# A graph layer in one program: rows normalised between evictions, a compare in four parts, eight row buffers at the end

## The chip, the core and the metric

The kernel runs on one core of a Trainium2 chip. The time is the device time of one execution in microseconds (us); lower is better. Engines: TensorE (PE; its weight loads are listed as PEld), VectorE (DVE), ScalarE (ACT), GpSimd (POOL) and SyncE (SP). Names with a q (SPq, POOLq, ACTq) are the queues on which an engine issues DMA transfers.

## What is computed

Four layers over 6250 nodes with 256 features and 206250 edges, each with a residual and a layer norm in front:

```python
# x: (6250, 256); src, dst, type: (206250,)
h = layernorm(x)
t = einsum('ni,rio->rno', h, W)             # 16 relations, 256 x 256 each
x = x + segment_sum(t[type, src] * w1, dst) # 1. typed messages
h = layernorm(x)
x = x + h + chosen_rows(ffn(h) * score)     # 2. upper half of the nodes by score
h = layernorm(x)
side = segment_sum(w0 * h[src], dst)
x = x + leaky(h*side @ W2.T + b2) + leaky((h+side) @ W1.T + b1)   # 3.
h = layernorm(x)
x = x + top2_of_8_experts(h)                # 4. hidden size 512 per expert
```

## The kernel before

The nodes lie in 49 blocks of 128 rows. All matmuls that matter here are in float32. Each engine has its own program; they meet through semaphores that count up, and a wait names the count it needs. The program goes through these parts in order of time:

**First part** (60 to 895 us). For each block b: SyncE loads x (`load_x`), VectorE takes statistics (`bn_stats`, `bn_aggr`), ScalarE the square root (`std_a`), VectorE the reciprocal and the normalised rows `h` (`norm_block`, L831; L843 writes `h`). TensorE transposes `h` into a PSUM bank (`transpose_a`), ScalarE copies that to `hT` (`copy_hT`), and TensorE multiplies it with all 16 relation matrices, in eight chunks of 512 columns over four PSUM banks, four matmuls of 128x512 a chunk (`table_block_pe`, L1838). Even chunks are evicted by VectorE (`evict`, L851), odd ones by ScalarE (L1674), into one of two buffers; ScalarE then issues the write of 2 MB to the table in DRAM (L1679). TensorE's order is: transpose block b+1, multiply block b. VectorE's and ScalarE's is: everything for the norm of the next block, then the evictions of one block, or the other way round; either way the norm of block b+2 starts after the last eviction of block b. `xa` and `hT` have two places, `h` and the statistics one.

**Second part** (910 to 3100 us), one step per block, 49 steps. GpSimd gathers the table's rows for 3 slots of 11 x 128 edges with one indirect DMA per 128 edges (L664, 33 a step); TensorE sums them with one-hot matrices that VectorE builds (L1871, L915). Beside that, the edges of a block are sorted into 51 buckets by source block, for layer 3: `rank_begin` (L979) subtracts the block's base (L986) and compares the 36 edge tiles of the block with the 51 bucket numbers (L991, bfloat16, 128 x 1836). `rank_split` (L997) then works through the four parts k of 9 tiles, between matmuls of TensorE (`rank_tiles` L1882, `table_tiles` L1905): L1011, L1016, L1020 (twice) and L1025. `add_window` (L919) adds a slot's sums (L925). In `step0` (L1081) the order on VectorE is split 0, window 1, split 1, window 2, split 2, the block's node sums, split 3, its norm, window 0 of the next step, `rank_begin` of the next step. Layer 2's hidden and output matmuls (L1944, L1953) of the block before run in the same steps.

**Third part** (3330 to 5290 us): layer 3 and the router of layer 4, with rows of earlier tiles already going through the experts. Each node's row is written twice into `sorted_d`, a DRAM array with a region for each expert.

**End** (5280 us on): the last 20 of the 106 tiles of 128 sorted rows, numbers 86 to 105. Per tile j: SyncE loads its rows (`end_rows`, L572, DMA at L577) and both weight matrices of its expert (`end_weights`, L580, 512 KB each, eight buffers); TensorE transposes the rows (`end_turn`, L2140), ScalarE copies (`end_turned`, L1779), TensorE multiplies (`end_hidden`, L2111), ScalarE applies relu and bias (L1787), TensorE multiplies again (`end_output`, L2118), VectorE scales with the gate (`end_result`, L1504), and GpSimd adds the rows to `out` by an indirect DMA (`add_result`, L723), which waits for the one before to land. VectorE also copies the bias (L1488) and, in `tile_gate` (L1490), the gate and the node numbers out of the tile's rows (L1496, L1497). VectorE's order is result j-1, bias j, gate j; TensorE's is turn j, hidden j-1, output j-2. The rows have two places, `tok[0]` and `tok[1]`:

```python
wait(sp, r_tr, j - 1)      # tile j-2 transposed
wait(sp, r_gate, j - 1)    # tile j-2's gate copied
sp.dma_start(tok[j % 2], sorted_d[bass.ds(at_row, P), :]).then_inc(r_in[j % 2], 16)
```

Before the rows of tile 91, the last full lists have to be filled up with pad rows (GpSimd, L762), and SyncE waits for these.

Of the kernel before, what the change touches and what calls it, by code (L numbers as in the profile page):

```python
# [12 lines left out]
P = 128  # L13
# [52 lines left out]
FULL_BY_LAST, FULL_AT_END, WEIGHT_BUFS = 2 * BLOCKS - 9, 2 * BLOCKS - 7, 8  # L66
# [6 lines left out]
def gnn_kernel(nc, x, edge_ints, dst_lanes, src_lanes, norm0, norm1_lanes, wrel, wr, br, w1, b1, w2, b2,  # L73
# [9 lines left out]
    with ctx:  # L83
# [201 lines left out]
        in_last, below_end = (stage4(EXPERTS * 2 * BLOCKS).rearrange("p (e n) -> p e n", e=EXPERTS) for _ in range(2))  # L285
        picked = sb("picked", [P, 3, BUCKETS], I32)
# [139 lines left out]
        def _(sp):  # L426
# [145 lines left out]
            def end_rows(j):  # L572

                at_row = tile_register(sp, row_sp, 1, j, SPARE_ROW)
                wait(sp, r_tr, j - 1)
                wait(sp, r_gate, j - 1)
                sp.dma_start(tok[j % 2], sorted_d[bass.ds(at_row, P), :]).then_inc(r_in[j % 2], 16)  # L577
                hold(sp)
# [37 lines left out]
            for j in range(FULL_AT_END, TILES):  # L616
                end_rows(j)
                if j + 1 < TILES:
                    end_weights(j + 1)
# [149 lines left out]
        def _(dve):  # L769
# [61 lines left out]
            def norm_block(b, q, times):  # L831

# [4 lines left out]
                dve.bn_aggr(mv[:, 0, :], st6[:, 0, :]).then_inc(a_mv, 1)  # L837
                dve.wait_ge(a_std, b + 1)
# [140 lines left out]
            def rank_begin(i):  # L979

                if isinstance(i, int) and i == 0:
# [6 lines left out]
                dve.wait_ge(t_cl, i + 1)  # L988

                wait(dve, t_rank, SPLITS * i)  # L990
                dve.tensor_tensor(in_bucket[:, :, :], iota_b[:, :].unsqueeze(1).broadcast_to([P, VISIT, BUCKETS]),  # L991
                                  in_block.unsqueeze(2).broadcast_to([P, VISIT, BUCKETS]),
                                  ALU.is_equal).then_inc(t_oh, 1)
                dve.wait_ge(t_oh, i + 1)
                return first

            def rank_split(i, k, first):  # L997
# [3 lines left out]
                dve.wait_ge(t_rank, m + 1)  # L1001
                if k + 1 < SPLITS:
# [67 lines left out]
            def block0(b):  # L1070
                first = rank_begin(b)
                for k in range(SPLITS):
                    rank_split(b, k, first)
# [7 lines left out]
            def step0(i):  # L1081
# [4 lines left out]
                for s in range(1, SLOTS):  # L1086
                    add_window(i, s)
# [11 lines left out]
                if more:  # L1099
# [3 lines left out]
                    rank_begin(i + 1)  # L1103
                if nodes:
                    node_route(i - 1)
# [4 lines left out]
            def first0():  # L1110
# [5 lines left out]
                rank_begin(0)  # L1116
                step0(0)
# [372 lines left out]
            def tile_gate(j, q, times):  # L1490
# [5 lines left out]
                dve.tensor_copy(gate_t[q], tok[q][:, bass.ds(GATES_AT + e, 1)])  # L1496
                dve.tensor_copy(node_t[q], tok[q][:, NODE_AT:ROW].bitcast(I32)).then_inc(r_gate, 1)  # L1497
# [8 lines left out]
            def tile_work(node, pair, e):  # L1506

                for q in range(2):
                    if e == 2 + q:
                        tile_bias(2 * pair + q, q)  # L1510
                    if e == 3 + q:
                        tile_gate(2 * pair + q, q, pair)
# [96 lines left out]
            def end_tile(j):  # L1609
                tile_bias(j, j % 2)  # L1610
                tile_gate(j, j % 2, j // 2)
# [42 lines left out]
        def _(act):  # L1654
# [32 lines left out]
            std_a(2)  # L1687
            copy_hT(2, 0)
            evict(1, 1, 0)
            with act.Fori(1, BLOCKS // 2) as j:  # L1690
                std_a(2 * j + 1)
                copy_hT(2 * j + 1, 1)
                evict(2 * j, 0, j)
                std_a(2 * j + 2)
                copy_hT(2 * j + 2, 0)
                evict(2 * j + 1, 1, j)
            evict(BLOCKS - 1, 0, BLOCKS // 2)
# [119 lines left out]
        def _(pe):  # L1817
# [64 lines left out]
            def rank_tiles(i, k):  # L1882
                m = SPLITS * i + k

                pe.wait_ge(t_oh, i + 1)
# [217 lines left out]
            def turn_tokens(j, q, times, bank):  # L2103
# [150 lines left out]
```

## Time and profile before

| | |
|---|---|
| median of 3 runs | 5527.09 us (5499.11 to 5537.53) |
| the profiled execution's own time | 5499.23 us |
| its span in the profile | 5497.4 us |
| TensorE busy | 4827.3 us, 88% |
| VectorE busy | 3492.0 us, 64% |
| GpSimd busy | 3105.4 us, 56% |
| ScalarE busy | 967.8 us, 18% |
| mean granted TensorE clock | 0.919 |

Busy shares are means over parts with different limits, so each part is read alone. The granted clock is the share of full speed that TensorE was given, with two levels, 1.2 and 2.4 GHz. GpSimd's busy time holds the issuing of its indirect DMAs; the transfers themselves run on the DMA engines.

### The profile page before, as it was taken

What the parts mean: (1) busy time and instruction counts of PE and PEld (TensorE: products, weight loads), DVE (VectorE), ACT (ScalarE), POOL (GpSimd) and SP (SyncE); (2) the same over time, 40 slices, a digit from 0 to 9 for tenths busy, and PEclk for the clock granted to TensorE, in tenths of its full rate; (3) what the DMA queues carried; (4) which work ended last, traced back from release to release, by engine and by line L of the source; (5) the groups of instructions that cost most, each with busy time, mean ns of one, the idle gap of its engine ahead of it and who ended that gap; (6) DMA issues with size and microseconds to landing.
All of it is one profiled execution on the core that took longest, in us unless ns stands there. A gap on an engine that the chain in (4) does not pass through costs nothing. (4 is left out here: it accounts for less than half of the span.)

```text
span 5497.4 us, 103797 instructions
## 1 busy us (share of the span) xinstructions
PE 4827.3 (88%) x33120; PEld 4188.9 (76%) x33120; DVE 3492.0 (64%) x11434; ACT 967.8 (18%) x2154; POOL 3105.4 (56%) x3023
## 2 busy tenths in 40 slices
PE   6888886889999989999999718899999999999975
PEld 2333333888888888888888608899999999999965
DVE  3222223677676766667766467788888888888840
ACT  1111110011111111111111101122222222222221
POOL 0000002777777777777777207667777777777721
PEclk9999997899899898889888859899999999999986
DMA  3333333333333333333333243355555555555554
GB/s 149 128 124 132 126 130 133 103 106 108 105 107 106 106 105 106 105 105 108 106 105 105 73 133 114 101 164 152 161 162 152 171 152 165 158 153 171 151 146 109
DMA packets 376991, 699.92 MB, mean 127 GB/s; under 512 B 103400, under 2 KB 249584, under 8 KB 370128
## 3 DMA queue, kind: packets, MB, share of 16 engines
q0 software_dynamic: 154416, 394.55, 25.8%
q1 hardware_dynamic: 201328, 188.78, 11.2%
q10 hardware_dynamic: 21168, 115.61, 5.4%
q8 instruction: 40, 0.66, 0.1%
q14 instruction: 39, 0.32, 0.0%
HBM read 536.78 MB, written 156.86 MB: 126 GB/s over the span
## 5 line engine op out<-in xcount | busy, mean ns | idle before, releaser
L664 POOL DMA_INDIRECT ring<-table,idx x1617 | 1665.8, 1030 | 1350.1 <-DVE idx L899 862.9
L734 POOL DMA_INDIRECT arena<-table,far_idx x1176 | 1156.7, 984 | 659.1 <-issue 337.5
L1871 PE MATMUL ps_seg<-onehot,ring 128*128 128x64 f32 x6468 | 860.1, 300 | 74.0 <-DMA ring<-table,idx 73.8
L1871 PEld LDWEIGHTS ps_seg<-onehot,ring 128*128 128x128 f32 x6468 | 855.3, 217 | 78.7 <-issue 39.7
L2069 PE MATMUL ps_y<-arena 128*128 128x128 f32 x4704 | 603.4, 279 | 32.4 <-DVE ring L1419 18.4
L2057 PE MATMUL ps_y<-ring,acc 128*128 128x128 f32 x4900 | 612.8, 275 | 0.0
L2069 PEld LDWEIGHTS ps_y<-arena 128*128 128x128 f32 x4704 | 566.6, 195 | 35.6 <-issue 19.2
L2057 PEld LDWEIGHTS ps_y<-ring,acc 128*128 128x128 f32 x4900 | 584.0, 192 | 2.2
L1838 PE MATMUL ps_seg<-arena,hT 128*128 128x512 f32 x1176 | 542.8, 613 | 0.0
L1910 PEld LDWEIGHTS ps_y<-arena 128*128 128x128 f32 x3528 | 429.6, 196 | 107.6 <-DVE arena L1025 92.8
L1910 PE MATMUL ps_y<-arena 128*128 128x102 f32 x3528 | 439.0, 280 | 69.5 <-DVE arena L1025 69.5
L851 DVE COPY arena<-ps_seg 128x512 f32<-128x512 f32 x196 | 135.6, 692 | 535.2 <-PE ps_seg L1838 535.2
L2043 PE MATMUL ps_seg<-arena 128*128 128x128 f32 x2646 | 372.2, 280 | 92.8 <-DVE arena L1383 92.8
L1838 PEld LDWEIGHTS ps_seg<-arena,hT 128*128 128x128 f32 x1176 | 229.2, 199 | 272.2 <-issue 272.2
L2043 PEld LDWEIGHTS ps_seg<-arena 128*128 128x128 f32 x2646 | 333.8, 193 | 112.2 <-issue 108.5
L1378 DVE TENSOR_SCALAR arena<-iota_w,pair,pair_w 128x128 f32<-128x128 f32 x1323 | 395.3, 362 | 0.0
L915 DVE TENSOR_SCALAR onehot<-iota_w,drel,ewt 128x64 f32<-128x64 f32 x1617 | 376.2, 332 | 13.6
L1730 ACT ACTIVATE ring<-ps_seg 128x384 f32<-128x384 f32 (+1 forms) x392 | 209.2, 534 | 787.3 <-PE ps_seg L2043 787.3
L1383 DVE TENSOR_SCALAR arena<-iota_w,pair,pair_w 128x128 f32<-128x128 f32 x1176 | 342.3, 360 | 0.0
L723 POOL DMA_INDIRECT out_x<-w_sb x106 | 171.5, 1618 | 274.2 <-DVE w_sb L1504 189.6
L1703 ACT ACT_TABLE_LOAD x48 | 61.6, 1283 | 1357.7 <-DVE mv L959 1357.7
L1894 PE MATMUL ps_seg<-arena,ones_bf 128*128 128x459 bf16 (+8 forms) x1764 | 240.5, 284 | 43.7 <-DVE arena L1011 32.2
(320 smaller groups left out, 6402.2 us busy)
## 6 DMA issues: line engine op xcount, KB each, us to landing
table<-arena ACTq DMA_DIRECT2D x49, 2048.0 KB, 6.6
w_sb<-in_ew SPq DMA_DIRECT2D x86, 512.0 KB, 6.0
onehot<-in_ew SPq DMA_DIRECT2D x86, 512.0 KB
ring<-table,idx POOLq DMA_INDIRECT x1617
arena<-in_ew SPq DMA_DIRECT2D x40, 512.0 KB, 5.5
arena<-table,far_idx POOLq DMA_INDIRECT x1176
w_sb<-sorted_d SPq DMA_DIRECT2D x106, 132.5 KB, 5.1
xa<-in_x SPq DMA_DIRECT2D x49, 128.0 KB, 5.2
```

The source lines that it names most:

```text
L664: pool.indirect_dma_start(ring[:, s, t, :], None, table0, bass.IndirectOffsetOnAxis(ap=idx[:, s, t:t + 1], axis=0)).then_inc(l0["rows"][s] ...
L734: pool.indirect_dma_start(far_rows[:, n, :], None, table1, bass.IndirectOffsetOnAxis(ap=far_idx[:, n:n + 1], axis=0)).then_inc(x_rows[c // ...
L915: ins = dve.tensor_scalar(onehot[:, s, t, :], iota_w[:, 0:WIN], drel[:, s, t:t + 1], ewt[:, s, t:t + 1], ALU.is_equal, ALU.mult)
L1378: dve.tensor_scalar(side_src[buf][:, j, :], iota_w[:, :], pair[:, 1, b0 + j:b0 + j + 1], pair_w[:, b0 + j:b0 + j + 1], ALU.is_equal, ALU.mult)
L1383: ins = dve.tensor_scalar(far_to[buf][:, j, :], iota_w[:, :], pair[:, 1, b:b + 1], pair_w[:, b:b + 1], ALU.is_equal, ALU.mult)
L1838: ins = pe.matmul(t_banks[c % 4][:, :], hT[:, q, k * P:(k + 1) * P], wrel_sb[:, k, c * CH:(c + 1) * CH], start=(k == 0), stop=(k == KD - 1))
L1871: ins = pe.matmul(ps_sum[s][:, k * WIN:(k + 1) * WIN], ring[:, s, t, k * P:(k + 1) * P], onehot[:, s, t, :], start=(t == 0), stop=(t == TG ...
L1894: pe.matmul(ps_rank[:, d * BUCKETS:end], ones_bf[:, :], tiles(0, SPLIT + 1 - d), start=(d == 1), stop=False, skip_group_check=True)
L1910: ins = pe.matmul(ps_tab[:, 0:2 * BUCKETS], at_rank[k % 2][:, t, :], fields[k % 2][:, t, :, :].rearrange("p a b -> p (a b)"), start=(k == ...
L2043: ins = pe.matmul(ps_edge[c % 2][:, j * P:(j + 1) * P], side_dst[c % ONEHOT_BUFS][:, j, :], side_src[c % ONEHOT_BUFS][:, j, :], start=True ...
L2057: ins = pe.matmul(ps_side[:, k * P:(k + 1) * P], rows, edge_sum[c % 2][:, j * P:(j + 1) * P], start=False, stop=(b == BUCKETS - 1), skip_g ...
L2069: ins = pe.matmul(ps_side[:, k * P:(k + 1) * P], far_rows[:, FETCH * c + j, k * P:(k + 1) * P], far_to[c % ONEHOT_BUFS][:, j, :], start=(c ...
```

## The change

In three places.

*First part.* `norm_block` is cut in two, `row_stats` and `row_norm`. The statistics of block b+2 stand behind VectorE's eviction of chunk 2 of block b, reciprocal and `h` behind that of chunk 4; ScalarE's square root stands in front of its eviction of chunk 3. TensorE's order is as before. The last two blocks have nothing to prepare and leave the loop.

*Second part.* The compare is made in four parts of 9 tiles (`rank_compare`). Parts 0 and 1 follow `rank_begin`, parts 2 and 3 stand in front of `add_window` 1 and 2 of the step itself. `t_oh` counts each part.

*End.* The tiles' rows have eight places of their own (`end_tok`), so that a load waits for the tile eight back; it also waits that the load two tiles back has landed. Rows come first in the last loop: rows 91, then rows j and weights j for j from 92.

```diff
+        end_tok = [stage4(ROW) for _ in range(ROW_BUFS)]
...
                 at_row = tile_register(sp, row_sp, 1, j, SPARE_ROW)
-                wait(sp, r_tr, j - 1)
-                wait(sp, r_gate, j - 1)
-                sp.dma_start(tok[j % 2], sorted_d[bass.ds(at_row, P), :]).then_inc(r_in[j % 2], 16)
+                if j - ROW_BUFS >= IN_LOOP:
+                    sp.wait_ge(r_tr, j - ROW_BUFS + 1)
+                    sp.wait_ge(r_gate, j - ROW_BUFS + 1)
+                sp.wait_ge(r_in[j % 2], 16 * (j // 2))
+                sp.dma_start(end_tok[(j - IN_LOOP) % ROW_BUFS], sorted_d[bass.ds(at_row, P), :]
+                             ).then_inc(r_in[j % 2], 16)
...
-            for j in range(FULL_AT_END, TILES):
+            end_rows(FULL_AT_END)
+            for j in range(FULL_AT_END + 1, TILES):
                 end_rows(j)
-                if j + 1 < TILES:
-                    end_weights(j + 1)
+                end_weights(j)
...
-            def table_block(b, q, times):
+            def table_block(b, q, times, more=True):
                 for c in range(0, T_CHUNKS, 2):
                     evict(b, q, times, c)
+                    if more and c == 2:
+                        row_stats(b + 2, q, times + 1)
+                    if more and c == 4:
+                        row_norm(b + 2, q)
...
             table_block(0, 0, 0)
-            norm_block(2, 0, 1)
             table_block(1, 1, 0)
-            with dve.Fori(1, BLOCKS // 2) as j:
-                norm_block(2 * j + 1, 1, j)
+            with dve.Fori(1, BLOCKS // 2 - 1) as j:
                 table_block(2 * j, 0, j)
-                norm_block(2 * j + 2, 0, j + 1)
                 table_block(2 * j + 1, 1, j)
-            table_block(BLOCKS - 1, 0, BLOCKS // 2)
+            table_block(BLOCKS - 3, 0, BLOCKS // 2 - 1)
+            table_block(BLOCKS - 2, 1, BLOCKS // 2 - 1, more=False)
+            table_block(BLOCKS - 1, 0, BLOCKS // 2, more=False)
...
-
-                wait(dve, t_rank, SPLITS * i)
-                dve.tensor_tensor(in_bucket[:, :, :], iota_b[:, :].unsqueeze(1).broadcast_to([P, VISIT, BUCKETS]),
-                                  in_block.unsqueeze(2).broadcast_to([P, VISIT, BUCKETS]),
+                return first
+
+            def rank_compare(i, k):
+
+                tiles = slice(SPLIT * k, SPLIT * (k + 1))
+                wait(dve, t_rank, SPLITS * (i - 1) + k + 1)
+                dve.tensor_tensor(in_bucket[:, tiles, :], iota_b[:, :].unsqueeze(1).broadcast_to([P, SPLIT, BUCKETS]),
+                                  in_block[:, tiles].unsqueeze(2).broadcast_to([P, SPLIT, BUCKETS]),
                                   ALU.is_equal).then_inc(t_oh, 1)
-                dve.wait_ge(t_oh, i + 1)
-                return first
...
                 for s in range(1, SLOTS):
+                    rank_compare(i, s + 1)
                     add_window(i, s)
...
                     rank_begin(i + 1)
+                    rank_compare(i + 1, 0)
+                    rank_compare(i + 1, 1)
...
-            def evict(b, q, times):
+            def evict(b, q, times, more=True):
                 for c in range(1, T_CHUNKS, 2):
+                    if more and c == 3:
+                        std_a(b + 2)
                     act.wait_ge(a_ch, T_CHUNKS * b + c + 1)
...
-                pe.wait_ge(t_oh, i + 1)
+                pe.wait_ge(t_oh, m + 1)
```

## Rows read from the trace of the kernel before

**Rows 1.** Table of stretches: start:end, length, busy us (instructions) per engine, granted clock, DMA share, GB/s

```profile
60.00:895.00 835.00, 704.88 (x1636) 306.97 (x1634) 186.67 (x391) 147.12 (x287) 0.00 (x0) 0.97 0.32 129
950.00:3090.00 2140.00, 1965.06 (x14621) 1816.87 (x14620) 1480.18 (x3879) 253.96 (x563) 1635.59 (x1588) 0.90 0.38 105
3600.00:5250.00 1650.00, 1650.00 (x13642) 1602.34 (x13641) 1367.13 (x5484) 448.55 (x1024) 1169.54 (x1133) 1.00 0.54 159
5327.50:5489.50 162.00, 99.02 (x422) 87.75 (x422) 14.39 (x65) 24.07 (x79) 26.61 (x18) 0.71 0.46 118
```

**Rows 2.** TensorE's waits, 64 to 892 us: for whom, us in total, times, longest

```profile
PE ps_t L1823 <- DVE h L843: 126.9, 47, 3.0
```

**Rows 3.** Timeline at two borders: start, us, engine, line, [idle before <- releaser]

```profile
515.13 0.41 DVE L843 TENSOR_SCALAR h<-xa,mv,rstd 128x256 f32<-128x256 f32 x1
515.60 0.44 PE L1823 MATMUL ps_t<-ident,h 128*128 128x128 f32 x2 [2.52 <-DVE h L843]
...
515.88 5.32 PE L1838 MATMUL ps_seg<-arena,hT 128*128 128x512 f32 x12
...
532.68 0.43 PE L1823 MATMUL ps_t<-ident,h 128*128 128x128 f32 x2 [2.90 <-DVE h L843]
```

**Rows 4.** Line L1838, fourth bank: ns min/median/max, first and last start us

```profile
L1838 PE MATMUL ps_h<-arena,hT x392: 592/592/593, 53.6 to 891.2; 128*128 128x512 f32 x196
```

**Rows 5.** Table of stretches, two of 20 us in the first part

```profile
600.00:620.00 20.00, 17.27 (x35) 7.57 (x36) 3.93 (x9) 3.07 (x6) 0.00 (x0) 0.84 0.28 111
...
660.00:680.00 20.00, 17.10 (x43) 7.43 (x42) 4.55 (x9) 3.32 (x7) 0.00 (x0) 1.00 0.29 114
```

**Rows 6.** Line L664, all gathers of the second part

```profile
L664 POOL DMA_INDIRECT ring<-table,idx x1617: 942/946/2640, 910.9 to 3069.1; - x180
```

**Rows 7.** Timeline of a step of the second part, GpSimd and VectorE

```profile
2011.68 0.62 DVE L1011 TENSOR_TENSOR arena<-ps_seg,arena 128x459 f32<-128x459 f32 x1
...
2035.54 0.94 POOL L664 DMA_INDIRECT ring<-table,idx  x1 [0.30 <-issue]
...
2036.53 2.07 DVE L991 TENSOR_TENSOR arena<-iota_b,arena 128x1836 bf16<-128x1836 bf16 x1
2036.78 2.63 POOL L664 DMA_INDIRECT ring<-table,idx  x1 [0.30 <-issue]
```

**Rows 8.** Table of stretches, three steps each, at lower and at full clock

```profile
2843.00:2980.00 137.00, 127.39 (x913) 118.59 (x912) 92.58 (x243) 16.32 (x36) 105.92 (x103) 0.86 0.37 105
2550.00:2670.00 120.00, 110.20 (x912) 101.52 (x910) 93.04 (x247) 16.26 (x36) 92.58 (x91) 1.00 0.38 107
```

**Rows 9.** Timeline of the same step: who waits for whom

```profile
2008.33 0.29 DVE L925 TENSOR_TENSOR acc<-acc,ps_seg 128x128 f32 x1 [0.86 <-PE ps_seg L1871]
...
2018.09 0.29 DVE L925 TENSOR_TENSOR acc<-acc,ps_seg 128x128 f32 x1 [2.64 <-PE ps_seg L1871]
...
2025.57 2.25 PE L1910 MATMUL ps_y<-arena 128*128 128x102 f32 x18 [1.57 <-DVE arena L1025]
```

**Rows 10.** Timeline of the end, one tile's ring

```profile
5447.61 0.48 DVE L1504 TENSOR_SCALAR w_sb<-ps_y,w_sb 128x256 f32<-128x256 f32 x1 [8.84 <-PE ps_y L2118]
...
5449.27 0.34 SPq L577 DMA_DIRECT2D w_sb<-sorted_d  x1
...
5451.47 0.66 PE L1823 MATMUL ps_seg<-ident,w_sb 128*128 128x128 f32 x2 [3.90 <-DMA w_sb<-sorted_d]
...
5457.86 0.48 DVE L1504 TENSOR_SCALAR w_sb<-ps_y,w_sb 128x256 f32<-128x256 f32 x1 [8.79 <-PE ps_y L2118]
```

**Rows 11.** Timeline of the end: rows of tile 91, scatter-adds of tiles 89, 104, 105

```profile
5327.52 0.35 SPq L577 DMA_DIRECT2D w_sb<-sorted_d  x1
...
5336.81 1.55 POOL L723 DMA_INDIRECT out_x<-w_sb  x1 [7.59 <-DVE w_sb L1504]
...
5484.75 1.55 POOL L723 DMA_INDIRECT out_x<-w_sb  x1 [2.98 <-DMA out_x<-w_sb]
...
5489.35 1.56 POOL L723 DMA_INDIRECT out_x<-w_sb  x1 [3.05 <-DMA out_x<-w_sb]
```

More of the change, by code:

```diff
@@ L65 @@
 LIST_STEPS, END_STEPS, PAD_STEPS = 17, 3, 8
-FULL_BY_LAST, FULL_AT_END, WEIGHT_BUFS = 2 * BLOCKS - 9, 2 * BLOCKS - 7, 8
+FULL_BY_LAST, FULL_AT_END, WEIGHT_BUFS, ROW_BUFS = 2 * BLOCKS - 9, 2 * BLOCKS - 7, 8, 8
 assert max(n for _, n in CHUNKS) <= CHUNK and GATHERED == NCH * FETCH and NCH % ONEHOT_BUFS == 0
@@ L831, in norm_block, with row_stats @@
             def norm_block(b, q, times):
+                row_stats(b, q, times)
+                row_norm(b, q)
+            def row_stats(b, q, times):
                 dve.wait_ge(a_x[q], 16 * times + 16)
@@ L837, in norm_block, with row_norm @@
                 dve.bn_aggr(mv[:, 0, :], st6[:, 0, :]).then_inc(a_mv, 1)
+            def row_norm(b, q):
                 dve.wait_ge(a_std, b + 1)
@@ L1001, in rank_split @@
                 dve.wait_ge(t_rank, m + 1)
+                dve.wait_ge(t_oh, m + 1)
                 if k + 1 < SPLITS:
@@ L1072, in block0 @@
                 for k in range(SPLITS):
+                    rank_compare(b, k)
+                for k in range(SPLITS):
                     rank_split(b, k, first)
@@ L1116, in first0 @@
                 rank_begin(0)
+                rank_compare(0, 0)
+                rank_compare(0, 1)
                 step0(0)
@@ L1488, in tile_bias, with tile_gate @@
                 dve.tensor_copy(bt1[q], eb1_sb[:, bass.ds(e * EC, EC)]).then_inc(r_bias, 1)
-            def tile_gate(j, q, times):
+            def tile_gate(j, q, times, rows):
                 e = tile_expert(j)
@@ L1495, in tile_gate @@
                 hold(dve)
-                dve.tensor_copy(gate_t[q], tok[q][:, bass.ds(GATES_AT + e, 1)])
-                dve.tensor_copy(node_t[q], tok[q][:, NODE_AT:ROW].bitcast(I32)).then_inc(r_gate, 1)
+                dve.tensor_copy(gate_t[q], rows[:, bass.ds(GATES_AT + e, 1)])
+                dve.tensor_copy(node_t[q], rows[:, NODE_AT:ROW].bitcast(I32)).then_inc(r_gate, 1)
             def take_result(j, q, banks):
@@ L1511, in tile_work @@
                     if e == 3 + q:
-                        tile_gate(2 * pair + q, q, pair)
+                        tile_gate(2 * pair + q, q, pair, tok[q])
                 if e == 6:
@@ L1610, in end_tile @@
                 tile_bias(j, j % 2)
-                tile_gate(j, j % 2, j // 2)
+                tile_gate(j, j % 2, j // 2, end_tok[(j - IN_LOOP) % ROW_BUFS])
             def end_result(j):
@@ L1686, in _ @@
             evict(0, 0, 0)
-            std_a(2)
             copy_hT(2, 0)
             evict(1, 1, 0)
-            with act.Fori(1, BLOCKS // 2) as j:
-                std_a(2 * j + 1)
+            with act.Fori(1, BLOCKS // 2 - 1) as j:
                 copy_hT(2 * j + 1, 1)
                 evict(2 * j, 0, j)
-                std_a(2 * j + 2)
                 copy_hT(2 * j + 2, 0)
                 evict(2 * j + 1, 1, j)
-            evict(BLOCKS - 1, 0, BLOCKS // 2)
+            copy_hT(BLOCKS - 2, 1)
+            evict(BLOCKS - 3, 0, BLOCKS // 2 - 1)
+            copy_hT(BLOCKS - 1, 0)
+            evict(BLOCKS - 2, 1, BLOCKS // 2 - 1, more=False)
+            evict(BLOCKS - 1, 0, BLOCKS // 2, more=False)
             act.wait_ge(s_c, 16 * N_CONSTS)
@@ L2101, in step1, with turn_tokens @@
                     sum_edges(tile, NCH - 1)
-            def turn_tokens(j, q, times, bank):
+            def turn_tokens(j, q, times, rows, bank):
                 pe.wait_ge(r_in[q], 16 * (times + 1))
-                transpose_block(tok[q], bank[:, 0:D], r_tr)
+                transpose_block(rows, bank[:, 0:D], r_tr)
             def tile_hidden(j, q, weights, bank):
@@ L2129, in tile_work @@
                         wait(pe, r_tT, j)
-                        turn_tokens(j, q, pair, turned)
+                        turn_tokens(j, q, pair, tok[q], turned)
                     if e == 4 + 2 * q:
@@ L2141, in end_turn @@
                 pe.wait_ge(r_tT, j - 1)
-                turn_tokens(j, j % 2, j // 2, END_BANKS[j % 2][0])
+                turn_tokens(j, j % 2, j // 2, end_tok[(j - IN_LOOP) % ROW_BUFS], END_BANKS[j % 2][0])
             def end_hidden(j):
```

## Prediction, on record before the run

> **What bounds the kernel now.** I read the table of stretches first [rows 1]. It splits the span into parts with different limits. In the first part (60 to 895 us) TensorE is busy 705 of 835 us; in the second (950 to 3090) 1965 of 2140; from 3600 to 5250 it is busy all the time at full clock, and nothing in the change touches that; in the last 162 us it is busy 99 us at a mean clock of 0.71.
>
> *First part.* The list of waits of TensorE [rows 2] holds one line alone: 126.9 us in 47 waits, all for VectorE's normalised rows `h`. The timeline at a block's border [rows 3] shows why: VectorE normalises the next block after its last eviction of this one, and ScalarE's square root comes after its own, so TensorE stands 2.52 and 2.90 us before it can transpose. Border to border is 532.68 - 515.60 = 17.08 us. By the first and the last matmul into the fourth bank [rows 4], (891.2 - 53.6 - 8.1) / 48 = 17.28 us is the mean, where 8.1 is 19 matmuls of 0.43 us. The 0.43 is (532.68 - 2.90 - 515.88) / 32, nearly. Mean and border differ because the clock falls at times: 0.84 granted in one 20 us stretch, 1.00 in a later one with the same work [rows 5].
>
> *Second part.* Here one has to look at GpSimd, though it is busy only 76%. Its gathers run from 910.9 to 3069.1 us, 1617 of them [rows 6]: 2158.2 / 1616 = 1.336 us each, 44.1 us for the 33 of a step. Undisturbed they start 1.24 us apart (0.94 busy and 0.30 of issue) [rows 7], and in front of none does it stand long for another engine: the median duration is 0.946, and in the timeline each has the same 0.30 in front. So this part runs at GpSimd's pace, 33 x 1.25 = 41.3 us a step plus what stretches single gathers. What stretches them most is in the same rows: the compare L991 runs from 2036.53 to 2038.60, and the gather that starts at 2036.78 takes 2.63 us instead of 0.94, ending 0.81 us after the compare does. I followed five steps in the timeline and found one gather of 2.14 to 2.64 us at the compare in each; 2640 ns is the longest of all 1617 [rows 6].
>
> TensorE is close behind. Three steps with its clock at 1.00 took 120 us, three with 0.86 took 137 us, for 912 and 913 matmuls [rows 8]: 40.0 and 45.7 us a step, one below and one above GpSimd's 44.1. It has small waits of its own for VectorE's chain, 1.57 us in front of L1910 [rows 9].
>
> *End.* A tile takes 5457.86 - 5447.61 = 10.25 us [rows 10], and the rows show a ring: result of one tile taken (5447.61), gate copied, the row load issued on SyncE (5449.27), rows there and transposed at 5451.47 after a wait of 3.90 us on TensorE, hidden and output matmuls, next result. It is closed by `end_rows`, which waits for the gate copy of the tile before last. The last two tiles, whose rows are all there, come 4.60 us apart [rows 11], and there the wait is for the scatter-add before.
>
> **The change, part by part.**
>
> *First part.* Statistics and square root of block b+2 go between the evictions of chunks 2, 3 and 4 of block b, so `h` is ready some 5 us before TensorE asks. It removes the wait; it adds no instruction. In the middle, VectorE's evictions are 2.7 us apart and each added piece is under 0.7 us (0.41 for `h` [rows 3]); with four banks a late eviction has three chunks of 1.7 us to spare. The load of x for block b+2 is issued when `h` of block b is made, as before two blocks ahead of its use. TensorE waits neither for the copy of the transpose of b+2 (it is needed a block later) nor for the table's DMA. New period: 17.08 less 2.90 of wait and 0.17 of drain (a matmul lasts 0.59 and the next starts after 0.43) = 14.0 us. Over 48 blocks 48 x (17.28 - 14.0) = **-157 us**. Of that, 47 x (2.70 + 0.17) = 135 is the wait and its drain, and about 23 the clock: a clock of 0.97 over 835 us [rows 1] is 50 us at 1.2 GHz, which does 25 us of work. That the clock stays up when TensorE never stands is what 3600 to 5250 shows, 1.00 in 1650 us [rows 1]. Bounds: 133 (no clock gain) to 160.
>
> The clock's part is where page and trace differ. The clock is 0.84 in 600 to 620 us [rows 5] with no wait in the whole part over 3.0 us [rows 2]. The Trainium skill, TensorE: Matmul & The Clock Gate, section "HAM oscillation", lays such falls to waits longer than any here. By that the falls are not the waits' doing and would stay, and the first part would give 135 in place of 157.
>
> *Second part.* The compare of 36 tiles x 51 (1836 elements, 2.07 us) becomes four of 459 elements. L1011 has the same 459 elements and takes 0.62 [rows 7]; a quarter of 2.07 is 0.52. I take 0.62, so VectorE does 4 x 0.62 = 2.5 for 2.07. The first two follow `rank_begin`. The gather starting 0.25 us after the compare still waits, but to 2037.15 and not 2038.60: 2.63 - 1.45 = 1.18 us. The second falls inside that gather, which by its end pattern (0.81 us after the release) is no longer to be held. The third and fourth stand in front of `add_window`, behind L1025; a gather held by L1025 is let go there and the next comes 1.25 us later, when the piece is over. So I take 1.45 saved a step, at most 48 x 1.45 = 70 us. If every piece held a gather for all its 0.62, 2.5 would stand for 1.69 and the part would lose 39. The third and fourth have cover on VectorE: it waits 0.86 and 2.64 us for TensorE at these two places [rows 9], and 0.62 fits in both. Nothing is queued behind them that TensorE waits for, so TensorE's own chain stays.
>
> But GpSimd's gain counts only as far as TensorE keeps up, and at 42.6 us a step it lies between its 40.0 and 45.7. Halves of each make 42.9. I take 43.1 with these sides, that is 48 x (44.1 - 43.1) = 48, less a longer tail after the last gather: **-45 us**. Bounds: -70, and +77 if TensorE stays at 45.7 throughout (48 x 1.6).
>
> This term, too, has a page against it. Rows first: the gather ends 0.81 us after the compare [rows 7]. The Trainium skill, SBUF — State Buffer, section "Who interferes with whom", says of `tensor_tensor` that it takes only the reading side of the shared ports, and infers that descriptor generation needs the writing side. By that the long gather is not the compare's doing, and the second part gives 0 in place of 45.
>
> *End.* Rows go to eight places and wait only for the tile eight back, so the ring above opens. SyncE no longer waits for r_gate at tile 91 (row load at 5327.52 [rows 11], held by a gate copy that waited for a scatter-add); it waits for the pad rows alone and starts some 2 us sooner. Result 89 then goes out by about 5334.5 instead of 5336.81. Sixteen scatters follow until tile 105. Bounds for one: 4.6 us [rows 11], and 6.3 if TensorE's clock stays as low as now (99 us busy for 15.8 tiles [rows 1]). TensorE has about 4.4 us a tile at full clock, and the weights (1 MB a tile, some 0.46 x 10.3 = 4.7 us of the DMA engines' time [rows 1], which is partly queueing) press on the scatters until the eight buffers hold the last tiles. I take 5.1: 5334.5 + 16 x 5.1 = 5416 against 5489.35, **-73 us**. Bounds 54 and 81.
>
> *Sum.* 157 + 45 + 73 = 275 below the profiled execution's 5499.2 (span 5497.4 and 1.8 around it): 5224. The median of the three runs is 28 above that execution, and the second part's play between two clocks is the likely place of such a spread. Since my 45 is already a mean over that play, I carry half of the 28: **5237 us**.
>
> **The rivals.**
>
> *The clock's falls stay in the first part* (the page's rule above). For it: the falls come at irregular distances. Against: 1.00 where TensorE never stands. 5237 + 23 = 5260.
>
> *The compare does not hold the gathers* (the other page's rule), or its four pieces hold them as long as one. For it: that the compare is the cause rests on the times in rows 7 alone. Against: that end was the same in all five steps I followed. 5237 + 45 = 5282.
>
> *TensorE takes over the second part at its lower clock.* Three steps in a row at 0.86 [rows 8] show that this can hold for a while. If it does for all steps, the part takes 48 x 45.7 and the kernel 5237 + 45 + 77 = 5359. Against: steps at 1.00 return in the trace.
>
> *Slower than before: the dense first part is granted 1.2 GHz.* Where matmuls run at that level each costs 0.43 us more; 32 of them are 13.7 a block. From 275 / 13.7 = 20 of the 48 blocks on it would eat every gain, and for all 48 the time is 5237 + 658 = 5895. Against: 1650 us of dense work at 1.00.
>
> *The change does not do what it says*, by a wait I overlook in the first part (`h` still late) : 5237 + 157 = 5394.
>
> **How the numbers follow.** Forecast 0.69, with its own range 5185 to 5290; clock's falls stay 0.09; no gain in the second part 0.10; TensorE at the lower clock throughout 0.08; `h` still late 0.03; slower 0.01. The low end takes all best bounds: 5499 - 160 - 70 - 81 = 5188. The high end 5300 takes in the first two rivals and a part of the third, and leaves 0.1 to 0.15 above. One per cent is 55 us, about what a measurement of this kernel can tell from none. All cases but the last are over 1% faster, and between them lie mixtures with little chance: faster 0.97, same 0.02, slower 0.01.
>
> **What would show it.** First part: the wait for `h` gone from TensorE's list, 14.0 us from transpose to transpose, clock 1.00, the part ending near 734 us. If the wait is gone and the clock still dips, the page was right. Second part: compares of 0.62 us and no gather above about 1.7 us; gathers 42.6 us a step if GpSimd sets the pace; if its issue gaps grow beyond 0.30 or it waits for row numbers, TensorE has taken over. End: row loads issued in a run, TensorE's wait for them gone, scatters 4.6 to 6 us apart. I am wrong if the part from 3100 to 5290 changes its length, if the scatter-adds slow below the weights' traffic to over 7 us, or if the second part grows.

## The result, and the profile after

The changed kernel takes 5218.59 us (median of 4 runs, 5216.68 to 5223.26) against 5522.96 us (5499.11 to 5537.53): a ratio of 0.9461, interval 0.9439 to 0.9482. The forecast was 5237 us in a range of 5185 to 5300. In a second series the ratio was 0.9467 (0.943 to 0.9503).

The terms of the forecast were made against one profiled execution, so they are compared in the same way: 5499.2 us before, 5216.7 us after, 282.5 us less. Four places cut both traces into the same pieces.

| piece | before, us | after, us | change | predicted |
|---|---|---|---|---|
| start to the first gather | 910.9 | 752.2 | -158.7 | -157 |
| first to last gather | 2158.2 | 2107.2 | -51.0 | -45, tail included |
| last gather to the row load of tile 91 | 2258.4 | 2247.8 | -10.6 | -2 |
| row load of tile 91 to the last scatter-add | 161.8 | 99.7 | -62.1 | -71 |
| last scatter-add to the end | 9.9 | 9.8 | 0 | 0 |

First the table of stretches of the kernel after: start:end, length, busy us (instructions) of TensorE's matmuls and weight loads, VectorE, ScalarE and GpSimd, granted clock, DMA share, GB/s. It answers [rows 1].

```profile
60.00:734.00 674.00, 672.94 (x1638) 301.09 (x1636) 181.28 (x387) 147.45 (x287) 0.00 (x0) 1.00 0.38 158
790.00:2930.00 2140.00, 1943.87 (x14761) 1791.00 (x14759) 1501.07 (x4104) 266.04 (x588) 1586.83 (x1588) 0.92 0.38 107
3350.00:5050.00 1700.00, 1695.95 (x13985) 1645.87 (x13984) 1398.01 (x5617) 461.18 (x1052) 1192.52 (x1156) 1.00 0.54 159
5105.00:5170.00 65.00, 48.24 (x278) 42.88 (x278) 7.93 (x38) 13.22 (x46) 15.65 (x11) 0.87 0.92 278
5170.00:5208.00 38.00, 23.57 (x145) 20.47 (x144) 7.51 (x31) 9.38 (x33) 13.59 (x9) 0.96 0.26 32
```

In the first part TensorE now does its 1638 matmuls in 672.94 busy us of 674 with the clock at 1.00; its list of waits is empty for this stretch, where [rows 2] held 126.9 us. The timeline from one border to the next (start, us, engine, line, [idle before <- releaser]) answers [rows 3]:

```profile
300.42 0.38 PE L1850 MATMUL ps_t<-ident,h 128*128 128x128 f32 x2
300.64 5.32 PE L1865 MATMUL ps_seg<-arena,hT 128*128 128x512 f32 x12
...
307.40 0.29 ACT L1682 ACTIVATE std<-mv,eps_c 128x1 f32<-128x1 f32 x1 [2.39 <-DVE mv L845]
...
310.04 0.15 DVE L850 RECIPROCAL rstd<-std 128x1 f32<-128x1 f32 x1
...
314.38 0.38 PE L1850 MATMUL ps_t<-ident,h 128*128 128x128 f32 x2
```

From transpose to transpose it is 13.96 us (14.0 predicted), and the square root and the reciprocal are done in the middle of the block. The fourth bank's line ends at 732.4 us (near 734 predicted), and the gathers' line, which answers [rows 6], starts 158.7 us earlier than before:

```profile
L1865 PE MATMUL ps_h<-arena,hT x392: 592/592/593, 54.6 to 732.4; 128*128 128x512 f32 x196
...
L668 POOL DMA_INDIRECT ring<-table,idx x1617: 942/947/1707, 752.2 to 2859.4; - x180
...
L1009 DVE TENSOR_TENSOR arena<-iota_b,arena x196: 626/631/654, 781.1 to 2868.6; 128x459 bf16<-128x459 bf16 x196
```

The three numbers after the count are the shortest, median and longest in ns. The compares take 0.631 us, and no gather takes more than 1.71 us where the longest was 2.64. The page's groups of instructions give the gathers' busy time in all, before the bar's end, and then the idle time before them: 1665.8 us before, 1615.8 after. That is 50.0 of the 51.0 us.

```profile
L668 POOL DMA_INDIRECT ring<-table,idx x1617 | 1615.8, 999 | 1189.8 <-DVE idx L913 698.3
```

At the end the scatter-adds follow one another while each waits only for the one before (timeline, answering [rows 11]). The first eight are 6.3 to 7.4 us apart, the last eight 4.4 to 5.0:

```profile
5107.16 1.48 SPq L580 DMA_DIRECT2D ring<-sorted_d  x2
...
5137.83 1.56 POOL L727 DMA_INDIRECT out_x<-w_sb  x1 [5.30 <-DMA out_x<-w_sb]
5145.22 1.56 POOL L727 DMA_INDIRECT out_x<-w_sb  x1 [5.83 <-DMA out_x<-w_sb]
...
5184.06 1.56 POOL L727 DMA_INDIRECT out_x<-w_sb  x1 [2.94 <-DMA out_x<-w_sb]
5188.59 1.56 POOL L727 DMA_INDIRECT out_x<-w_sb  x1 [2.98 <-DMA out_x<-w_sb]
...
5206.86 1.56 POOL L727 DMA_INDIRECT out_x<-w_sb  x1 [2.81 <-DMA out_x<-w_sb]
```

### The profile page after: what moved, and what is told of

Same layout as the page of the kernel before. It is cut to its first block and busy times, and to the rows that moved or that the text cites. A ratio compares the mean times of both kernels' runs of the same rounds, so it can differ in the third digit from the quotient of the medians.

```text
span 5214.9 us, 104136 instructions
## 1 busy us (share of the span) xinstructions
PE 4717.3 (90%) x33120; PEld 4106.5 (79%) x33120; DVE 3487.9 (67%) x11581; ACT 966.2 (19%) x2154; POOL 3055.6 (59%) x3023
## 3 DMA queue, kind: packets, MB, share of 16 engines
q1 hardware_dynamic: 201328, 188.78, 11.8%
## 5 line engine op out<-in xcount | busy, mean ns | idle before, releaser
L668 POOL DMA_INDIRECT ring<-table,idx x1617 | 1615.8, 999 | 1189.8 <-DVE idx L913 698.3
L1898 PE MATMUL ps_seg<-onehot,ring 128*128 128x64 f32 x6468 | 837.7, 295 | 88.2 <-DMA ring<-table,idx 87.7
L1898 PEld LDWEIGHTS ps_seg<-onehot,ring 128*128 128x128 f32 x6468 | 831.8, 212 | 94.6 <-issue 52.7
L1865 PE MATMUL ps_seg<-arena,hT 128*128 128x512 f32 x1176 | 522.7, 594 | 0.0
L727 POOL DMA_INDIRECT out_x<-w_sb x106 | 171.3, 1616 | 209.2 <-DVE w_sb L1528 72.3
```

The lines of the kernel that those rows point to most:

```text
L668: pool.indirect_dma_start(ring[:, s, t, :], None, table0, bass.IndirectOffsetOnAxis(ap=idx[:, s, t:t + 1], axis=0)).then_inc(l0["rows"][s] ...
L1865: ins = pe.matmul(t_banks[c % 4][:, :], hT[:, q, k * P:(k + 1) * P], wrel_sb[:, k, c * CH:(c + 1) * CH], start=(k == 0), stop=(k == KD - 1))
L1898: ins = pe.matmul(ps_sum[s][:, k * WIN:(k + 1) * WIN], ring[:, s, t, k * P:(k + 1) * P], onehot[:, s, t, :], start=(t == 0), stop=(t == TG ...
```

## The experiments

Three kernels hold one part of the change each; a ratio is always against the kernel before, run beside it.

**First part alone.** The edits to `norm_block`, `table_block` and `evict` of the change, nothing else.

> The kernel before with the first part of the change alone. Theory: TensorE's wait for the normalised rows and the falls of its clock go together, both with nothing given back later: the part ends at 734 us and the whole time falls by 157 us, to a ratio of 0.971 to 0.972. Rival: the later parts meet the earlier finish with a wait of their own (the gathers of the second part start earlier, but the second part is no shorter or longer for another phase of TensorE's clock), and less than 140 or more than 175 us arrive.

Measured: 5340.35 us against 5506.59, ratio 0.9695 (0.9666 to 0.9723). First gather at 752.0 us, as in the whole change. The gain is 168 us by the ratio for the 157 expected, with 157 inside the interval. In the profiled execution, the second slowest of six (5360.98 us), the rest of the kernel did not stay as it was: its gathers took 2185.4 us for 2158.2, and GpSimd waited for row numbers 50.9 us beyond its longest wait (the first, for the whole first part), against 6.1 us before. Its list of waits (for whom, us in total, times, longest):

```profile
POOL ring L664 <- DVE idx L909: 748.4, 47, 697.5
```

The timeline in front of one of the longest of these waits (2319 to 2332 us):

```profile
2321.19 0.42 DVE L1075 TENSOR_TENSOR y<-ps_y,b_sb 128x256 f32<-128x256 f32 x1 [3.02 <-PE ps_y L1966]
...
2327.33 0.29 DVE L935 TENSOR_TENSOR acc<-acc,ps_seg 128x128 f32 x1 [0.87 <-PE ps_seg L1884]
...
2328.57 0.94 POOL L664 DMA_INDIRECT ring<-table,idx  x1 [4.50 <-DVE idx L909]
```

VectorE, which computes the row numbers (L909), had itself been standing for TensorE. So the second part has a spread of its own, whatever is changed ahead of it.

**Compare alone.** `rank_compare` in four pieces, nothing else.

> The kernel before with the compare in four parts alone. Theory (GpSimd sets the pace and the long compare stretched one gather a step): 1617 gathers in 2107 us instead of 2158, whole time 40 to 65 us less, ratio 0.988 to 0.993. Rival 1 (the compare does not hold the gathers): no gather time gained, ratio 0.998 to 1.002. Rival 2 (TensorE at its lower clock takes over): GpSimd stands for row numbers or free slots, time from no change up to 77 us more.

Measured: 5444.65 us, ratio 0.9891 (0.9857 to 0.9924). Gathers from 909.7 to 3016.1 us, 2106.4 in all and 51.8 less than before, the longest 1.709 us; their busy time 1615.1 us. All as expected.

**The compare whole, but with one operand in PSUM.** This tells whether the compare is what stretches the gather, and by what: the operation stays one piece of the same 1836 elements. The bucket numbers change their memory and, with it, their type (float32 for bfloat16).

```diff
+        iota_ps = ps_seg[1][:, CH // 2:CH // 2 + P]
...
+            dve.wait_ge(a_ev_s, 4 * BLOCKS + 2)
+            dve.tensor_copy(iota_ps, iota_w[:, :])
...
-                dve.tensor_tensor(in_bucket[:, :, :], iota_b[:, :].unsqueeze(1)
+                dve.tensor_tensor(in_bucket[:, :, :], iota_ps[:, 0:BUCKETS].unsqueeze(1)
```

> The kernel before with its compare in one piece of 2.07 us, but the 51 bucket numbers are read from PSUM instead of SBUF, so that one source is left in SBUF. Theory (what holds the gather is a VectorE instruction with both sources in SBUF): no gather near 2.6 us is left at the compare, 1.65 us a step less, the gathers take about 2080 us instead of 2158, and the time falls by 60 to 80 us if TensorE keeps up (ratio 0.985 to 0.989), more than the four parts bring. Rival (any VectorE instruction of that length, or its writes, hold the gather): gathers of 2.6 us stay and the time is that of before.

Measured: 5453.54 us, ratio 0.9895 (0.9859 to 0.9931). The compare takes the same 2.07 us, and the long gather at it is gone. By line, then its list of waits:

```profile
L992 DVE TENSOR_TENSOR arena<-ps_seg,arena x49: 2070/2071/2072, 940.2 to 3009.8; 128x1836 bf16<-128x1836 f32 x49
...
L665 POOL DMA_INDIRECT ring<-table,idx x1617: 940/946/1705, 911.4 to 3027.1; - x180
```

```profile
POOL ring L665 <- DVE idx L900: 898.9, 35, 856.6
POOL ring L665 <- issue: 482.2, 1582, 0.4
```

The gathers' busy time fell by 73.7 us (1665.8 to 1592.1), and of that 42.5 were left in the end, because GpSimd now waited 42.3 us for row numbers beyond the first wait (6.1 before). Two things follow. A compare whose two sources lie in SBUF holds a gather; with one in PSUM it doesn't. Counted over all 1617 gathers of each trace: in the kernel before, L991 was running 0.1 to 0.2 us into 49 of them, and all 49 were held; here L992 was running there in 94, and none was. The type is not what frees them, since L1025 of the kernel before, float32 with both sources in SBUF, holds gathers too (below). And GpSimd's gain counts only as far as the rest keeps up, as the prediction had feared; here that took 31 of the 74 us. I had expected gathers in 2080 us and 60 to 80 us off the whole time, more than the four parts bring. They took 2115.7, and by its ratio the kernel gained 58 us, where the four parts gained 60: no difference that these intervals can tell.

**The end alone.** `ROW_BUFS`, the loads and their places.

> The kernel before with the eight row places alone. Theory: the end is a matter of its own: from the load of tile 91's rows to the last scatter-add 100 us instead of 162, time 62 to 68 us less, ratio 0.987 to 0.989. Rival: part of the gain at the end hangs on the earlier parts of the change: less than 50 us.

Measured: 5446.06 us, ratio 0.9891 (0.9858 to 0.9925), 60 us for the 62 to 68 expected; from the row load of tile 91 to the last scatter-add 100.8 us for 100. The product of the three ratios, 0.9695 x 0.9891 x 0.9891, is 0.9485, and the whole change gave 0.9461 and 0.9467: the parts add up, with 10 to 13 us more together than the product gives, which is inside the intervals.

**The whole change without the compare.**

> The changed kernel with its compare in one piece again, as before. Theory (GpSimd's pace): gathers in 2158 us plus what GpSimd waits for TensorE (0 to 37 us in the runs so far), 51 to 75 us over the changed kernel: 5262 to 5286 us, ratio to the kernel before 0.956 to 0.961, and a wider spread of runs. Rival (the parts' gains overlap, so that the compare matters less once the rest is done): less than 40 us.

Measured: 5289.75 us against 5510.79, ratio 0.9592 (0.9555 to 0.963). Against 0.9467 that is 69 us for the compare, where alone it brought 60; the two agree within their intervals. In the profile the gathers took 2172.7 us for 2107.2 with it.

**The whole change again, beside the next runs.**

> The changed kernel once more, as the measure for the runs beside it. Expected 0.946 of the kernel before, as measured; gathers in 2107 us with no wait of GpSimd.

Measured: 5211.16 us (5209.74 to 5221.54), gathers' busy time 1617.7 us.

**Norm of block b+2 behind the last eviction, not between them.** This puts back a short wait of TensorE.

```diff
-                    if more and c == 2:
+                    if more and c == 6:
                         row_stats(b + 2, q, times + 1)
-                    if more and c == 4:
                         row_norm(b + 2, q)
...
-                    if more and c == 3:
+                    if more and c == 7:
                         std_a(b + 2)
```

> The changed kernel with the whole norm of block b+2 on VectorE behind the last eviction of block b, and the square root in front of ScalarE's last eviction: TensorE waits again, but by my reckoning 1.2 us a block instead of 2.7. Theory (the falls of the clock come with the waits): the first part ends 48 x 1.4 = 65 us later, at about 800 us, and the granted clock is below 1.00 again at places, up to 20 us more. Rival (the page: waits this short do not lower the clock, its falls have another cause): clock at 1.00 throughout or falls as irregular as before, no matter how long the wait is.

Measured: 5257.9 us in one run. Stretch, waits of TensorE, timeline at a border:

```profile
60.00:780.00 720.00, 682.29 (x1638) 297.21 (x1637) 184.75 (x382) 147.06 (x287) 0.00 (x0) 1.00 0.36 148
```

```profile
PE ps_t L1849 <- DVE h L854: 37.7, 47, 0.8
```

```profile
303.85 0.44 PE L1849 MATMUL ps_t<-ident,h 128*128 128x128 f32 x2 [0.81 <-DVE h L854]
```

The last matmul into the fourth bank starts at 780.4 us, 48.0 later than with no wait. The waits are 37.7 of that and 47 drains of 0.17 us another 8. The clock took nothing: it is 1.00 with waits of 0.8 us, where it had been 0.97 with waits of 2.5 to 3.0 us at the same place. I had expected a wait of 1.2 us and falls of the clock; both were wrong.

**PSUM operand in place of the four pieces, with the rest of the change.** If the held gathers are what is left, this should beat the change.

> First part and end of the change, and the compare in one piece with the bucket numbers from PSUM in place of the four parts. By the stretch of the gathers alone (138 us before, 88 with four parts, 64 with PSUM) it should gain 24 us on the changed kernel. Theory A, GpSimd alone sets the pace: 5195 us, 0.995 of the changed kernel. Theory B, TensorE takes over in places (GpSimd stood 32 us in the run with PSUM alone): what is gained in stretch is lost in waits of GpSimd, 0.998 to 1.004 of the changed kernel.

Measured: 5222.77 us, ratio 0.9501 (0.9451 to 0.9551), in runs of 5204.59, 5205.05, 5240.49 and 5242.96. The gathers of the profiled run, the fastest one, took 2089.9 us, 17 less than after. So less holding is worth something, but two of four runs lose more than that again: the median is 1.004 of the changed kernel's, the upper end of theory B. GpSimd's waits, by which theory B should show, could be looked at in the fastest run alone, where there were 0.6 us.

**The same, with the rank's second part ahead of the one-hots of the next step's slot 2.**

```diff
-                        prepare(i + 1, s)
+                        prepare_idx(i + 1, s)
+                        if s < SLOTS - 1:
+                            prepare_onehots(i + 1, s)
...
+                    if more and s == SLOTS - 1:
+                        prepare_onehots(i + 1, s)
```

> As the run before, and in each step VectorE works through part 2 of the ranking ahead of the one-hot matrices of the next step's slot 2 (2.5 us), which TensorE needs only a step later. Theory: TensorE's lower clock in the second part hangs on its two waits for that ranking (0.9 and 1.6 us close together); they shrink, the clock is over 0.96 in the part instead of 0.92, TensorE needs 40 us a step or less and never takes over, GpSimd's pace of 42.4 us a step rules: gathers in 2083 us, whole time 20 to 28 us below the changed kernel (5190 to 5200 us). Rival: the low clock has another cause; then clock and time stay as in the run before.

Measured: 5208.16 us (5202.5 to 5214.32), ratio 0.9459 (0.9422 to 0.9496). TensorE's wait for VectorE went as meant, from 63.6 us (the first line, the kernel before this edit) to 18.5 (the second):

```profile
PE ps_y L1930 <- DVE arena L1040: 63.6, 48, 1.6
```

```profile
PE ps_y L1940 <- DVE arena L1046: 18.5, 46, 0.7
```

TensorE was busy 1914 us of the 2040 from 800 to 2840 for 1861 before the edit, with its clock at 0.91 for 0.94; that compares the slowest of four runs with the fastest of four. The expected clock of over 0.96 did not come. Over the whole execution, the four runs were granted 0.931 to 0.934 and took 5202 to 5214 us; before the edit two runs granted 0.932 and 0.934 took 5243 and 5240. So the edit seems to make the same low clock cost less, though four runs of each don't show it: the intervals overlap. At 5208 against 5211 us this kernel can't be told from the changed one.

**Less of the weights at the end.** From tile 94 on only 16 columns of each weight matrix are loaded, which takes nearly all of that traffic away. The kernel leaves out the rest of these weights and computes with old ones, so its result is not the layer's.

```diff
+                w = slice(0, 16) if j >= IN_LOOP + WEIGHT_BUFS else slice(0, EHID)
+                v = slice(0, 16) if j >= IN_LOOP + WEIGHT_BUFS else slice(0, D)
```

> The changed kernel, but from tile 94 on only 16 columns of each weight matrix are loaded (the rest of the buffer keeps the weights of eight tiles before; this part of the computation is left out). Theory A (the weights' traffic delays the landing of the scatter-adds): scatter-adds 4.5 to 4.8 us apart from the start instead of 6.3 to 7.4 for the first eight, the whole time 12 to 16 us less. Theory B (TensorE's clock or the chain over three engines sets the first eight): spacing stays over 6 us.

Measured: 5202.89 us in one run. From the ninetieth result on the first eight are 4.5 to 4.9 us apart, the last eight 4.4 to 4.6 but for one of 5.1:

```profile
5123.92 1.56 POOL L729 DMA_INDIRECT out_x<-w_sb  x1 [3.09 <-DMA out_x<-w_sb]
5128.44 1.57 POOL L729 DMA_INDIRECT out_x<-w_sb  x1 [2.96 <-DMA out_x<-w_sb]
5133.32 1.56 POOL L729 DMA_INDIRECT out_x<-w_sb  x1 [3.30 <-DMA out_x<-w_sb]
```

The 16 of them take 73.8 us in place of 89.1. The weights' traffic is what makes the first half slow, and it costs 15 us. (TensorE's clock rose in these eight as well, 0.90 to 1.00; the next run tells the two apart.)

**Three places for rows, not eight.** `ROW_BUFS` 8 to 3.

> The changed kernel with three row places instead of eight. By the rows alone three are enough: a place comes free with the gate copy, two scatter-adds before the rows are due, and a load takes 2 to 5 us; then time and spacing stay. But SyncE issues the weights behind the rows, so these no longer run eight tiles ahead. Theory (the traffic of 1 MB a tile costs a scatter-add 1.8 us wherever it falls): the last eight spacings grow from 4.5 to about 6.3 us and the time by 8 to 14 us. Rival: no change.

Measured: 5220.73 us in one run. The sixteen scatter-adds take 95.6 us in all, 6.5 more: 4.6 us for the first, 5.9 to 6.9 for the next twelve, then 5.2, 4.5 and 4.6. They still wait for the one before:

```profile
5177.48 1.55 POOL L727 DMA_INDIRECT out_x<-w_sb  x1 [5.31 <-DMA out_x<-w_sb]
5183.72 1.56 POOL L727 DMA_INDIRECT out_x<-w_sb  x1 [4.69 <-DMA out_x<-w_sb]
```

Three places already open the ring of [rows 10]. With fewer places the weights are loaded later, since SyncE has one order for both, and so they lie beside more of the scatter-adds. I had expected 8 to 14 us on the whole time; the end gave 6.5, and the 5220.73 of the one run lies among those of the changed kernel (5209.74 to 5223.26). The first eight spacings, read as a stretch here and in the run before, also tell the weights' traffic from TensorE's clock:

```profile
5115.29:5164.11 48.82, 36.10 (x223) 30.95 (x221) 7.43 (x35) 13.27 (x45) 12.47 (x8) 0.97 0.79 217
```

```profile
5119.28:5156.60 37.32, 34.72 (x228) 30.97 (x227) 7.52 (x35) 12.29 (x44) 12.47 (x9) 1.00 0.58 92
```

At nearly the same clock (0.97 and 1.00) a scatter-add took 6.10 us with the weights loaded (217 GB/s) and 4.67 without (92 GB/s).

## Why the prediction was right, step by step

**First part: right in size and cause.** The wait is gone, the period is 13.96 us for 14.0, and the part gave 158.7 us for 157. That the clock's share (about 23 us) would come too was the open point, and a page of the Trainium skill spoke against it. Measured: 1.00 with no wait, 1.00 with 0.8 us, 0.97 with 2.5 to 3.0 us once every 17 us. In the kernel with waits of 0.8 us 45.7 of the 48.0 us are wait and drain. The Trainium skill, TensorE: Matmul & The Clock Gate, section "HAM oscillation", lays such falls to longer waits than any of these; here they came with the 2.5 to 3.0 us waits and left with them. At which length between 0.8 and 2.5 us it turns was not tried.

**Second part: the size right by luck, since two errors cancelled.** The chain had two links. The first: the compare holds the gather. It does (50.0 us of busy time gone with four pieces, 73.7 with the PSUM operand). The prediction took 70 from the compare, and 50 came: the changed kernel's gathers still took 1615.8 us, where 1617 of 0.945 are 1528. What else holds them is in the step's timeline:

```profile
1825.20 1.36 DVE L1042 TENSOR_TENSOR arena<-iota_w,arena 128x1152 f32<-128x1152 f32 x1
1826.29 1.09 POOL L668 DMA_INDIRECT ring<-table,idx  x1 [0.30 <-issue]
1826.47 0.63 DVE L1009 TENSOR_TENSOR arena<-iota_b,arena 128x459 bf16<-128x459 bf16 x1
...
1849.11 1.36 DVE L1042 TENSOR_TENSOR arena<-iota_w,arena 128x1152 f32<-128x1152 f32 x1
1849.65 1.64 POOL L668 DMA_INDIRECT ring<-table,idx  x1 [0.30 <-issue]
```

Both gathers end 0.82 us after L1042 does (1827.38 after 1826.56, 1851.29 after 1850.47), the same ending as at the old compare in [rows 7]. L1042 too has both sources in SBUF; it is L1025 of the kernel before, four times a step. The compare's piece that runs inside the first of them adds nothing. L1037 (L1020 before), both sources in SBUF too, does the same. I took all gathers that last more than 0.985 us and laid what each has over 0.945 to the operation of VectorE that ended 0.78 to 0.85 us before the gather did; that accounts for all but 0.1 of 135.8 us before and of 85.7 after. The compare's share fell from 78.7 us to 4.6, as predicted or better. But that of L1042 and L1037 grew from 56.3 us in 242 gathers to 80.3 in 349, though neither operation was touched; with the compare's pieces between them the gathers start at other moments beside them. This is the term that was missing. All other operations together come to 0.7 us in either trace: 3 of the 292 gathers in which the one-hots of the kernel before (L915) were running took over 0.975 us. Two sources in SBUF are not the only way to hold a gather, though: L1084, which scales rows of one SBUF tensor, is among these others with 0.2 us in three gathers.

The second link: TensorE would take part of the gain. In both profiled runs of the changed kernel it took none: GpSimd waited 0.9 and 0.6 us in all beyond its first wait, and the gathers' 51.0 us are their busy time's 50.0. So 43.1 us a step was right (2107.2 / 1616 x 33 = 43.0) for another reason than the one given: 50 and no discount, not 70 less a discount. Yet the takeover is real. It shows as GpSimd's waits for row numbers in the first part alone (50.9 us), the PSUM operand (42.3), the end alone (29.7) and the change without the compare (29.1).

How it comes about the traces show step by step. [rows 8] compares paces of TensorE, not of the part: GpSimd starts its gathers 1.34 and 1.33 us apart in the two stretches. In the kernel before, TensorE goes from steps of some 47.5 us at a clock of 0.82 to steps of 39.9 at 1.00 and back, so that it falls behind the gathers and catches up. From a step's first gather to its first sum pass at least 15.6 us. In all thirteen profiled executions GpSimd waited, for 0.9 to 5.5 us a step, only in steps in which this lag was 32 us or more (up to 36.4), and the lag never passed 24.2 us where the compare was in four parts, nor in the two kernels with the PSUM operand and the rest of the change. The prediction's 42.9 a step is TensorE's mean over both paces, and a mean does as long as the lag stays short. Why the lag builds up in some executions and not in others, that is, why several steps in a row are granted 0.82, stays open. So does whether it is the compare in four that prevents it: its six traces fit that, but nothing shows how it would.

Whether the compare is the cause rested on timelines alone, and the PSUM operand settles it: what ended the long gather was one source's move out of SBUF (and its type, which L1042 rules out). The Trainium skill, SBUF — State Buffer, section "Who interferes with whom", infers that `tensor_tensor` leaves descriptor generation alone. The runs show the contrary where both sources are in SBUF: 2.63 us for 0.94. The same section also says that an operation of VectorE with two SBUF inputs contends with a GpSimd instruction that reads SBUF (a gather reads its row numbers there), and with at most one, outside some modes, not at all. The prediction left that sentence out; the runs agree with it, 49 of 49 gathers held against none of 94.

**End: the mechanism right, one term mis-sized.** The term that was off is "I take 5.1" for a scatter-add's spacing. From the ninetieth result on, sixteen took (5206.86 - 5117.76) / 16 = 5.57 us each. The bounds of 4.6 and 6.3 nearly are its two halves: 6.3 to 7.4 while the weights flow (DMA share 0.92 from 5105 to 5170), 4.4 to 5.0 behind them (0.26). The low end was named right, but the upper was laid to TensorE's clock, and it is the weights' traffic: without it the first eight spacings fell to 4.5 to 4.9, and with it they were 6.10 on average at a clock of 0.97. Sixteen times 0.47 is 7.5 us, most of the 8 by which this term fell short of 73. (It gave 65: 62.1 and 2.7 from the row load of tile 91, which came 1.8 us behind the scatter-add that follows the pad rows, for 4.5 before; 2 were predicted.)

**Rest.** Some 8 us came that no term had. 3.9 are the second part's tail, for which I had deducted 3 as a loss: TensorE's last sums start 11.9 us after the last gather, 15.8 before. Another 3.9 lie between these sums and GpSimd's first gather of the third part (199.9 us for 203.8), which the change doesn't touch; their cause is open. Both vary from trace to trace (11.8 to 22.2 and 199.9 to 205.7 in all thirteen), so I count them as luck.

**The half of 28.** By the terms 5224 was forecast and 5216.7 came. The other 11 of the 18 us are the allowance: the kernel after has its median 2 us above its profiled execution, and a spread of 7 us where the kernel before had 38. I had named the play between TensorE and GpSimd as its place, and then carried half of it over to a kernel in which GpSimd doesn't wait. And the 28 themselves rested on three executions: in the later series of seven the kernel before has medians of 5504.81 to 5510.79, only 6 to 12 us above the profiled one.

## What to carry to other kernels

An engine that issues gathers one by one is a bound of its own though it looks three quarters busy: multiply its count by its pitch, and look in the timeline for single issues that are longer than the median, and what runs on VectorE beside them. Where an operation with both sources in SBUF holds them, cutting it in pieces helps in part, and moving one source to PSUM takes this operation's whole hold away; others of the same kind may then hold more. And the next engine must be able to keep up, or the gain comes back as waits: compare how far it lags behind, step by step, rather than its mean pace. And a stall on TensorE can cost more than its length: 2.7 us a block cost 3.3.

## What the hardware showed that I had not expected

- A VectorE operation on two SBUF sources holds an indirect gather issued beside it until 0.82 us after its own end (2.07 us compare: a gather of 2.63 us; 1.36 us at L1042: one of 1.64 us). The same 2.07 us with one source in PSUM held none of the 94 gathers beside it.
- In the kernel before, TensorE worked through the second part in steps from 47.5 us at a granted clock of 0.82 to 39.9 at 1.00, while GpSimd kept to 42 to 47 us a step. In all thirteen traces GpSimd waited only where TensorE's sums had come to lag 32 us or more behind the gathers.
- Short waits of TensorE of 0.8 us once every 15 us left its clock at 1.00 over 720 us; 2.5 to 3.0 us once every 17 us brought it to 0.97 over the part and 0.84 in single stretches [rows 5].
- Scatter-adds in a row, each waiting for the one before, are 4.5 us apart when little else is loaded, at a DMA share of 0.26 (1.56 us issue and 2.9 us until landed), and up to 7.4 us beside loads that fill the DMA engines to 0.92.
